# Another order of experts in the second pass, and a split wait between the passes

### Which function is being tuned?

```python
def _L0_ffn_ref(x, router_w, w1, w2, w3):
    ...
    topk_probs, topk_idx = jax.lax.top_k(probs, TOP_K)
    topk_probs = topk_probs / (jnp.sum(topk_probs, axis=-1, keepdims=True) + 1e-09)
    ...
    h1 = jnp.einsum('nc,ehc->neh', flat, w1)
    h3 = jnp.einsum('nc,ehc->neh', flat, w3)
    h = _silu(h1) * h3
    y = jnp.einsum('neh,ech->nec', h, w2)
    out = jnp.einsum('ne,nec->nc', gates, y)
    ...
x = x + _L0_ffn_ref(_layernorm(x, axis=-1), ...)
```

### What was edited?

The class index of the second pass is turned by one: a token whose second expert is 7 gets class 0, one whose second expert is e gets class e + 1, and the tile table turns classes back into experts. The table code computes the number of scatters that belong to tiles of experts 0 to 6 in the first pass, where expert 7 has at least six tiles in the second pass; else it is the number of all of them. SyncE waits for that number before the first tile of the second pass, and for all scatters before the seventh. A token's first and second expert differ, so expert 7's rows in `joined` come only from first-pass tiles of experts 0 to 6.

```diff
-        enum = sb("enum", [P, NE])
+        enum = sb("enum", [P, TOPK, NE])
+        first_done = sb("first_done", [1, 2], I32)
...
+        OPENING = 6
...
             def tile_body(st):
                 if st.opens:
                     load_rows(st)
-                if st.bounded and st.g() == NT:
+                if opens_second(st):
+                    sp.wait_ge(table_ready, 2)
+                    _, ahead = nc.values_load_multi_w_load_instructions(first_done[0:1, 0:2], engines=[mybir.EngineType.SP], min_val=16, max_val=(NT + 1) // 2 * 16)
+                    for lane in range(SL):
+                        sp.wait_ge(out_scattered[lane], ahead[lane // GT])
+                if opens_second(st, -OPENING):
                     for lane in range(SL):
                         sp.wait_ge(out_scattered[lane], scattered_before(NT, lane))
...
+            link(pool.tensor_scalar(enum[:, 1, 1:NE], enum[:, 0, 1:NE], -1.0, None, ALU.add))
+            link(pool.memset(enum[:, 1, 0:1], float(NE - 1)))
...
-                        ins = dve.tensor_tensor(picks[p][:, :, k, :], enum[:, :].unsqueeze(1).to_broadcast([P, GB, NE]),
+                        ins = dve.tensor_tensor(picks[p][:, :, k, :], enum[:, k, :].unsqueeze(1).to_broadcast([P, GB, NE]),
...
-            dve.tensor_scalar(tile_cols[:, 1, :], tile_e, float(NE - 1), None, ALU.min)
+            tstep(dve.tensor_scalar(opening, tile_e[:, 1:2], 0.0, float(NE), ALU.is_equal, ALU.mult))
+            dve.tensor_scalar(tile_cols[:, 1, 0:1], tile_e[:, 0:1], float(NE - 1), None, ALU.min)
+            dve.scalar_tensor_tensor(out=tile_cols[:, 1, 1:2], in0=tile_e[:, 1:2], scalar=-1.0, in1=opening, op0=ALU.add, op1=ALU.add)
...
             dve.tensor_copy(packed[:, :], packedf).then_inc(packed_ready, 1)
+            tstep(dve.tensor_scalar(long_opening[0:1, :], tiles[0:1, 1, 0:1], float(OPENING), None, ALU.is_ge))
+            tstep(dve.scalar_tensor_tensor(out=ahead_done[0:1, :], in0=tile_end[0:1, 0, NE - 2:NE - 1], scalar=float(-NT), in1=long_opening[0:1, :], op0=ALU.add, op1=ALU.mult))
+            tstep(dve.tensor_scalar(done_pair[0:1, 0:1], ahead_done[0:1, :], float(NT + 1), 2.0, ALU.add, ALU.max))
+            tstep(dve.tensor_copy(first_done[:, 0:1], done_pair[0:1, 0:1]))
+            tstep(dve.tensor_scalar(first_done[:, 1:2], done_pair[0:1, 0:1], float(NT // 2 * 2 + 1), None, ALU.min))
+            dve.tensor_scalar(first_done[:, :], first_done[:, :], 1, 4, ALU.logical_shift_right, ALU.logical_shift_left).then_inc(table_ready, 1)
```

More of the change, by code:

```diff
@@ L295, in build @@
         tile_e, tile_s, tile_f, tile_last = [carve(TOPK) for _ in range(4)]
+        opening, long_opening, ahead_done, done_pair = carve(1), carve(1), carve(1), carve(2)
         twice = carve(TOPK)
@@ L760, in _ @@
             link(pool.iota(sR[:, 0:NE].bitcast(I32), pattern=[[1, NE]], base=0, channel_multiplier=0))
-            link(pool.tensor_copy(enum[:, :], sR[:, 0:NE].bitcast(I32)))
+            link(pool.tensor_copy(enum[:, 0, :], sR[:, 0:NE].bitcast(I32)))
             for c in range(TOPK):
-                link(pool.tensor_scalar(carry[:, c, :], enum[:, :], 1.0, float(REGION // P), ALU.add, ALU.mult))
+                link(pool.tensor_scalar(carry[:, c, :], enum[:, 0, :], 1.0, float(REGION // P), ALU.add, ALU.mult))
+            link(pool.tensor_scalar(enum[:, 1, 1:NE], enum[:, 0, 1:NE], -1.0, None, ALU.add))
+            link(pool.memset(enum[:, 1, 0:1], float(NE - 1)))
             link(pool.memset(wseh[:, :], 0.0))
@@ L1282, in _ @@
             dve.wait_ge(totals_ps, 1)
-            bins = enum[:, :].unsqueeze(1).to_broadcast([P, TOPK, NE])
+            bins = enum[:, 0, :].unsqueeze(1).to_broadcast([P, TOPK, NE])
             tstep(dve.scalar_tensor_tensor(out=total, in0=bins, scalar=float(-REGION), in1=totals, op0=ALU.mult, op1=ALU.add))
```

### What did one profiled run look like?

How to read it: one execution, slowest core, us unless ns; L and a number is a source line. 1 busy time by engine, 2 the same in 40 slices (tenths; PEclk the granted TensorE clock), 3 DMA queues, 4 the chain that set the end, 5 groups by cost and what they waited for, 6 DMA issues and landing times.

```text
span 1206.1 us, 37583 instructions
## 1 busy us (share of the span) xinstructions
PE 1077.2 (89%) x9577; PEld 808.9 (67%) x9578; DVE 947.3 (79%) x3565; ACT 758.3 (63%) x1784; POOL 691.6 (57%) x762
## 2 busy tenths in 40 slices
PE   3999999898989899999999669999999499999994
PEld 2777776663965555555555438888888488888884
DVE  4688888758537788888888757899989478999985
ACT  2788777777436677767667526666666256666663
POOL 4155555400623788888888853666666435666664
PEclk9999999999999999999999889999999899999997
DMA  6966666538675678787784128888788356554562
GB/s 171 234 199 211 204 219 205 193 134 215 177 223 169 176 198 205 200 198 189 194 205 140 54 80 184 215 215 206 195 226 216 99 105 136 129 129 112 128 132 64
DMA packets 288541, 207.56 MB, mean 172 GB/s; under 512 B 149959, under 2 KB 265138, under 8 KB 288466
## 3 DMA queue, kind: packets, MB, share of 16 engines
q1 hardware_dynamic: 270962, 161.52, 52.5%
q0 software_dynamic: 17504, 45.13, 11.9%
HBM read 94.56 MB, written 88.67 MB: 152 GB/s over the span
## 4 chain that ended last, share of the span: by engine, by line
PE 56%; DVE 11%; issue 11%; DMA 9%; POOL 8%; SPq 3%; ACT 2%; DVEq 0%; POOLq 0%; ACTq 0%
PE bank L1655 8%; PE bank L1656 7%; PE bank L1657 7%; DMA routed<-work,spare 6%; PE bank L1670 4%; PE bank L1669 4%; PE bank L1671 3%; POOL routed L839 3%; PE bank L1466 3%; DVE spare L1038 2%; PE bank L1434 2%; PE bank L1453 2%; PE bank L1449 2%; DVE slots L1095 2%; DVE spare L1213 2%
## 5 line engine op out<-in xcount | busy, mean ns | idle before, releaser
L997 ACT ACTIVATE slots<-bank 128x256 f32<-128x256 f32 x426 | 163.0, 383 | 191.6 <-PE bank L1657 180.7
L1655 PE MATMUL bank<-slots,spectral 128*128 128x256 f16 x852 | 235.0, 276 | 24.8 <-DMA slots<-joined 13.3
L1656 PE MATMUL bank<-slots,spectral 128*128 128x256 f16 x852 | 234.1, 275 | 0.0
L1657 PE MATMUL bank<-slots,work 128*128 128x256 f16 x852 | 234.0, 275 | 0.0
L1337 DVE SCALAR_TENSOR_TENSOR slots<-bank,slots 128x256 f32<-128x256 f32 x426 | 178.7, 420 | 68.0 <-ACT slots L997 60.9
L874 POOL DMA_INDIRECT joined<-work,slots x142 | 138.4, 974 | 105.8 <-issue 62.6
L874 POOL DMA_INDIRECT out_dram<-work,slots x142 | 137.5, 968 | 102.2 <-issue 56.1
L1343 DVE TENSOR_TENSOR slots<-slots 128x256 f16<-128x256 f32 x426 | 176.7, 415 | 1.5 <-issue 1.5
L1002 ACT ACTIVATE slots<-slots 128x256 f16<-128x256 f32 x426 | 174.2, 409 | 4.5 <-DVE slots L1337 4.5
L1669 PE MATMUL bank<-spectral,slots 128*128 x852 | 152.2, 220 | 6.6 <-DVE work L1361 5.3
L839 POOL DMA_INDIRECT routed<-work,spare x128 | 134.7, 1052 | 33.2 <-issue 30.7
(11 more groups left out here) (273 smaller groups left out, 2919.5 us busy)
## 6 DMA issues: line engine op xcount, KB each, us to landing
saved_states<-slots SPq DMA_DIRECT2D x32, 768.0 KB, 4.7
slots<-saved_states SPq DMA_DIRECT2D x32, 768.0 KB
work<-routed SPq DMA_DIRECT2D x71, 260.0 KB
xring<-in_x_dram SPq DMA_DIRECT2D x64, 256.0 KB, 3.0
work<-joined SPq DMA_DIRECT2D x71, 130.0 KB
conv_spectrum<-xring SPq DMA_DIRECT2D x33, 256.0 KB, 2.4
work<-in_adj_dram SPq DMA_DIRECT2D x32, 256.0 KB, 3.6
work<-conv_spectrum SPq DMA_DIRECT2D x32, 256.0 KB
```

The lines of the kernel that those rows point to most:

```text
L997: act.activation(act1[c], h1_of(st, 0, c), ACT.Silu, scale=1.0 / WS).then_inc(act1_ready, 1)
L1655: pe.matmul(o, hi[:, at], xh, start=True, stop=False)
L1656: pe.matmul(o, hi[:, at], xl, start=False, stop=False)
L1657: ins = pe.matmul(o, lo[:, at], xh, start=False, stop=True)
```

### How long did it take before?

| what | value |
|---|---|
| time, median of 3 runs | 1212.74 us (1210.02 to 1222.41) |
| time of the profiled execution | 1207.88 us |
| its span in the trace | 1206.1 us |
| TensorE products, busy | 1077.2 us, 89% of the span |
| VectorE busy | 947.3 us, 79% |
| ScalarE busy | 758.3 us, 63% |
| GpSimd busy | 691.6 us, 57% |

### Did it help?

The kernel now needs 1.3% less time.

| what | before | after |
|---|---|---|
| time, median | 1213.82 us (4 runs, 1210.02 to 1222.41) | 1197.13 us (4 runs, 1196.11 to 1199.18) |
| span of the profiled execution | 1206.1 us | 1195.4 us |
| TensorE products, busy | 1077.2 us, 89% | 1077.4 us, 90% |

The ratio is 0.9871 with a 95% interval of 0.9833 to 0.9909: faster by 1.3%, or 16.7 us between the medians. TensorE's busy time over the whole span is the same to 0.2 us, so on balance what went is idle time.

A forecast was written before the change was run, and what follows sets the result against it. The prediction took TensorE's wait for rows between the expert passes as the bound where the change acts: 1212.7 - 15.3 (removed path) + 0.5 (table steps) = 1197.9 us, leaned to 1197 us, range 1190 to 1206 us.

The forecast's parts named there:

- 11.33 us of idle time: Between the expert passes: TensorE stands still 11.33 us because the second pass's first load waits for every first-pass scatter.
- 2.03 us of slow products: First 18 TensorE products of the second pass: about 4.0 us instead of 1.97, counted as removable.
- 1.94 us of a second idle time: TensorE before the second pass's second tile, at 970.24 us: 1.94 us more lost, counted as removable.
- the 0.9 us taken off: Forecast total: lowered from 1197.9 to 1197 us, leaning slightly lower since the profiled execution was below the median.
- The cover: Second pass's start: six tiles at 3 us keep TensorE working until about 971 us, past the last scatter's landing at 961.3.
- The second pass hands the gain on: Rest of second pass: TensorE, busy 87.53 of 90 us at full clock, sets the pace, so the gain should reach the end.
- The price of the table work: Added table steps on VectorE and GpSimd: should cost under 0.5 us on the path.

### Why was the prediction right?

**The main cause.** The kernel became 16.7 us faster (1213.82 to 1197.13 us, ratio 0.9871, interval 0.9833 to 0.9909), because TensorE no longer waits at the passage from the first pass of the experts to the second. In the kernel before it stood still for 11.33 us until all scatters of the first pass had landed and the first load behind them had come, and 1.94 us more for the second tile. In the changed kernel the first six tiles of the second pass belong to expert 7, whose rows come only from tiles that were scattered long before. Their first load goes out 18.7 us before the last scatter is issued, and TensorE has no idle time ahead of any of the first seven tiles. From the second product of the first pass's last tile to the start of the second pass's second tile it is 3.37 us instead of 18.53. With the wait for all scatters put back, and the new order and the table work left in, the idle time returned (10.94 and 1.96 us, the same stretch 18.18 us), and the kernel took 1209.84 us.

**The sum.** The forecast took 11.33 us of idle time, 2.03 us of slow products and 1.94 us of a second idle time off the path, 15.3 us in all; the trace shows 15.16 us. It predicted 1197 us, in a range of 1190 to 1206, and 1197.13 us was measured. The size of the gain was understood; that the times agree to 0.1 us is luck. The sum itself came to 1197.9 us, the 0.9 us taken off had no term behind it, and the median it started from stood for three runs that lay 12 us apart.

**The cover.** The forecast had six tiles of 3 us each outlast the drain of the scatters (the time until the last of them has landed). In the changed kernel the seventh tile's load was held back until 966.05 us, and TensorE came to that tile at 973.83 us; with 2.7 us for the load to land, an estimate from the other kernels' traces, its rows were there some 5 us early. With two tiles ahead instead of six TensorE waited 5.75 us for the third, the opening became 8.2 us longer than with six, and the time was 1203.68 us. So the gain is the work that covers the drain, and six tiles are enough.

**The second pass hands the gain on.** The forecast expected the gain to pass on to the end, since TensorE is busy 97% of the second pass at full clock. From the second tile on the pass took 222.37 us before and 222.76 us after, so nothing but 0.4 us was given back.

**The price of the table work.** The forecast allowed 0.5 us, with no row behind it. From the last scatter of the router's stage to the first product of the experts it is 8.38 us before and 8.34 us after: the added steps ran on VectorE before the first load went out, and nothing on the path became longer.

**Two terms were one wait.** The forecast counted the first tile's 18 products at half clock (4.0 us instead of 1.97) as a loss of their own, and the 1.94 us of idle time behind them as another. With 45 products, whose result is not used, added to the kernel before, so that this tile ran at full clock, the wait behind it grew from 1.94 to 3.82 us, and the second tile started 11.63 us after the last scatter's issue instead of 11.89. Both terms were one wait for the second tile's load, which had to follow the row numbers that SyncE reads in between (4.8 us until that load went out). The sum came out right, since the loads' path is as long as the two terms together.

**What stays open.** The times of each kernel spread over 3 to 15 us, and part of it lies in the graph stage, which the change hardly touches: the last scatter of the router's stage was issued between 711.6 and 719.9 us in five traces. The kernel with the wait put back came out 3 us below the kernel before (ratio 0.9965, interval 0.9939 to 0.9991), and its trace has no gain of that size where the change acts. Against that kernel the changed one is only 12.7 us faster, less than the 15.16 us that the traces show at the passage; against 19 later runs of the kernel before (median 1212.91 us) it is 15.8 us. So the passage is shown to be worth about 15 us, and the differences from it, to either side, aren't assigned.

The Trainium skill, page "DMA: Bandwidth & Descriptors", section "Anatomy of one DMA — SWDGE (gpsimd) path", gives a transfer issued by GpSimd a fixed cost of about 2.0 us, most of it until the write is confirmed. The traces agree in kind: the last scatter of the first pass took 2.6 to 2.9 us from its issue to the release of the wait in the four kernels in which a tile's load was held up by it until TensorE had to wait. In the changed kernel it took about 3.6 us (the load behind the wait went out 3.80 us after the issue, against 2.75 to 3.07 us in the others); the DMA engines were busy to 0.80 from 960 to 964 us, and to 0.21 in the kernel before, but no run tested whether that is the reason. Other work covers this delay; no run tried to shorten it.

### What carries over to other kernels?

Where one stage scatters to places that the next stage gathers from, ask which rows the next stage needs first, and put first those whose writers end early; the wait for everything can then move behind as much work as its drain takes. Size that work from the trace: last scatter issued, plus its landing, plus the first load behind it (here 2.6 to 3.6 and about 3 us; the longer time was that with other work going on). When terms of an idle stretch are added up, look whether they lie on one path: a slow clock ahead of a wait costs next to nothing if the next load comes no sooner (here the second tile started 11.63 us after the last scatter's issue with the clock kept up, and 11.89 us without).

### What did the runs show that was not expected?

What the slow clock cost behind the wait differed between the kernels by about 1.6 us. In the kernel before, the clock was back by the second tile of the second pass, which then took 2.98 us. In the kernel with the wait put back, whose waits are about as long, that tile still ran at half clock:

```profile
972.00:976.00 4.00, 3.02 (x15) 2.16 (x16) 0.98 (x3) 0.94 (x3) 0.00 (x0) 0.50 0.51 110
```

It is a row of windows of that kernel: granted clock 0.50, the lower of the two levels (1.2 of 2.4 GHz), and the tile took 977.53 - 972.98 = 4.55 us. In the kernel with the 45 added products it took 4.60 us. Why the clock was back in one and not in the others isn't shown. The Trainium skill, page "TensorE: Matmul & The Clock Gate", section "Part 1: The HAM clock gate (the "warmup" mystery)", names the same two levels and advises not to fit a model to the number of slow products, as it varies from run to run. The traces agree: behind nearly the same wait 18 products were slow in one kernel and 33 in another, and the second tile lost 0 us in one and 1.6 us in the other.

Another 3 to 5 us of idle time, of which the forecast did not speak, lie just ahead of the passage in every trace. After the change TensorE waits 2.71 us for VectorE before the second product at 950.24 us, and 1.04 us before the one at 955.60 us; before the change it was 3.22 and 1.04 us. The change was not aimed at them, and no run looked for their cause.
